# Second cross-attention: square sums of the first key piece taken on ScalarE, and the context scaling of GpSimd moved behind the tree of maxima

## The edit

For the first piece of keys (tiles 0 to 3) ScalarE no longer writes 512 squares per partition in one instruction: it issues eight activations of 64 columns, one for each tile and head, and each also writes the sum of its squares into `n2`. VectorE's first reduction then covers tiles 4 to 7 only. In GpSimd's program, the scaling of the context rows of batch j waits until the tree of maxima of batch j is done, and the powers are issued one batch further ahead around it.

```diff
@@ GpSimd
-                scale_context(0)
                 key_recips(1)
-                for j in range(1, BATCHES):
+                for j in range(BATCHES):
+                    pool.wait_ge(mx_ready, j + 1)
                     scale_context(j)
-                    if j + 1 < BATCHES:
-                        key_recips(j + 1)
+                    if j + 2 < BATCHES:
+                        key_recips(j + 2)
@@ square_keys, ScalarE
-                A.activation(ksq[:, lo:hi, :], ps[:, KB + p % 2, 0:(hi - lo) * P].rearrange("p (k d) -> p k d", d=P),
-                             ACT.Square).then_inc(k_squared, 1)
+                if p == 0:
+                    if j >= 2:
+                        act.wait_ge(krec_ready, j - 1)
+                    for k in range(lo, hi):
+                        for h in range(2):
+                            cols = slice(64 * h, 64 * h + 64)
+                            ins = A.activation(ksq[:, k, cols], ps[:, KB, k * P + 64 * h:k * P + 64 * h + 64], ACT.Square,
+                                               accum_out=n2[:, j % 2, k, h:h + 1])
+                else:
+                    ins = A.activation(ksq[:, lo:hi, :],
+                                       ps[:, KB + p % 2, 0:(hi - lo) * P].rearrange("p (k d) -> p k d", d=P), ACT.Square)
+                ins.then_inc(k_squared, 1)
@@ sum_squares, VectorE
-                lo, hi = HALVES[half]
+                lo, hi = HALVES[half] if half else (4, 8)
```

## The program it belongs to

```python
def rmsnorm(x, gamma):
    norm = jnp.sqrt(jnp.sum(x * x, axis=-1, keepdims=True)) * x.shape[-1] ** (-0.5)
    return x / jnp.maximum(norm, RMS_EPS) * gamma
xn = layernorm(x, ln_x_g, ln_x_b)          # x is the context here
ln = layernorm(latents, ln_l_g, ln_l_b)
q = ln @ Wq.T
kv = jnp.concatenate([xn @ Wkv.T, ln @ Wlkv.T], axis=1)
k, v = (kv[..., :INNER], kv[..., INNER:])
q, k, v = (split_heads(q), split_heads(k), split_heads(v))
qn = rmsnorm(q, qn_g) * SCALE
kn = rmsnorm(k, kn_g)
attn = jnp.einsum('bhid,bhjd->bhij', qn, kn)
attn = jnp.where(full_mask[:, None, None, :], attn, -jnp.finfo(attn.dtype).max)
attn = jax.nn.softmax(attn, axis=-1)
out = jnp.einsum('bhij,bhjd->bhid', attn, v)
```

## Baseline

| | before |
|---|---|
| time, median of 3 | 1212.91 us |
| time of the profiled execution | 1212.72 us |
| span of its profile | 1210.9 us |
| busy: TensorE matmul | 1114.8 us (92%) |
| busy: VectorE | 786.5 us (65%) |
| busy: ScalarE | 555.0 us (46%) |
| busy: GpSimd | 584.4 us (48%) |
| 848 to 896 us, in this stage: TensorE / VectorE / ScalarE / GpSimd busy | 45.38 / 39.97 / 21.18 / 29.58 us of 48 |
| granted TensorE clock, 848 to 896 us | 1.00 |

### Profiler output for the unedited kernel

One profiled execution on the slowest core, in us unless ns is written; L12 is line 12 of the kernel. 1 busy time (PEld: TensorE's weight loads), 2 busy tenths in 40 slices (PEclk: granted clock), 3 DMA queues, 4 the chain that ended last, 5 costly groups with the idle time before them and its releaser, 6 DMA issues. The chain is left out here.

```text
span 1210.9 us, 21258 instructions
## 1 busy us (share of the span) xinstructions
PE 1114.8 (92%) x7203; PEld 868.1 (72%) x7203; DVE 786.5 (65%) x1889; ACT 555.0 (46%) x951; POOL 584.4 (48%) x464
## 2 busy tenths in 40 slices
PE   6999999999999889899978999789999878979997
PEld 4667777777777547656656899678998755758897
DVE  5467776786786457699945889678888634641112
ACT  3587777777776314244433333443443312414431
POOL 5467767766776244157742343675665305320110
PEclk9999999999999899899988999899999879969999
DMA  6153311311220000112102332714543000010110
GB/s 133 41 150 70 81 41 41 81 41 41 67 55 1 1 1 0 43 44 69 35 2 68 76 89 51 166 46 100 125 113 94 22 0 1 1 53 21 50 36 18
DMA packets 115855, 65.54 MB, mean 54 GB/s; under 512 B 91356, under 2 KB 110920, under 8 KB 115784
## 3 DMA queue, kind: packets, MB, share of 16 engines
q1 hardware_dynamic: 115784, 64.62, 22.2%
HBM read 63.86 MB, written 0.52 MB: 53 GB/s over the span
## 5 line engine op out<-in xcount | busy, mean ns | idle before, releaser
L545 POOL TENSOR_TENSOR l_probs_low<-l_probs,l_probs_high 128x512 fp32r<-128x512 f32 x96 | 127.6, 1329 | 130.1 <-ACT l_probs L504 130.1
L503 ACT ACTIVATE l_probs_high<-ps 128x512 fp32r<-128x512 f32 (+1 forms) x208 | 124.7, 600 | 84.1 <-PE ps L398 82.8
L2242 DVE SCALAR_TENSOR_TENSOR X<-ps,gates,X 128x128 f32<-128x128 f32 x328 | 88.3, 341 | 115.0 <-PE ps L2113 114.4
L615 DVE TENSOR_REDUCE l_mx<-ps 128x1 fp32r<-128x1602 f32 x64 | 116.8, 1824 | 64.1 <-PE ps L375 64.1
L643 DVE TENSOR_TENSOR l_probs_low<-l_probs,l_probs_high 128x512 fp32r<-128x512 f32 (+1 forms) x112 | 118.5, 1063 | 27.2 <-ACT l_probs L504 26.9
L2170 ACT ACTIVATE e_hid<-ps,e_b 128x1024 f32<-128x1024 f32 x68 | 75.9, 1116 | 124.3 <-PE ps L2103 124.3
L2113 PEld LDWEIGHTS ps<-e_w,e_hid 128*128 128x128 f32 x1088 | 126.5, 193 | 5.9 <-issue 2.2
L2113 PE MATMUL ps<-e_w,e_hid 128*128 128x128 f32 x1088 | 128.3, 277 | 1.8 <-issue 1.8
L504 ACT ACTIVATE l_probs<-ps 128x512 f32<-128x512 f32 (+1 forms) x208 | 123.9, 596 | 0.0
L1584 POOL TENSOR_TENSOR l_krec<-l_n,nhalf 128x26 f32<-128x26 f32 x16 | 71.6, 4476 | 65.2 <-DVE l_n L1878 65.1
L396 PE MATMUL ps<-l_u_high,l_ctxT_high 97*128 97x512 f32 (+1 forms) x208 | 89.1, 428 | 1.8 <-ACT l_probs L504 0.8
(11 more groups left out here) (355 smaller groups left out, 2461.4 us busy)
## 6 DMA issues: line engine op xcount, KB each, us to landing
l_ctxT<-in_ctxT SPq DMA_DIRECT2D x32, 600.4 KB, 4.6
ctx_nat<-in_ctx SPq DMA_DIRECT2D x16, 576.0 KB
l_ctx<-in_ctx SPq DMA_DIRECT2D x16, 576.0 KB
wide_context<-in_ctx SPq DMA_DIRECT2D x9, 576.0 KB
e_w<-in_w SPq DMA_DIRECT2D x18, 256.0 KB, 3.0
e_w<-in_w SPq DMA_DIRECT2D x64, 64.0 KB, 1.9
e_context<-in_ctx SPq DMA_DIRECT2D x7, 576.0 KB
X<-in_x SPq DMA_DIRECT2D x1, 512.0 KB, 3.8
```

Of the source, the lines that this page charges most:

```text
L503: nc.scalar.activation(ph[0:r, s, :], score, ACT.Exp).then_inc(probs_high, 1)
L545: return nc.gpsimd.tensor_tensor(out, x, high, ALU.subtract)
L615: nc.vector.tensor_reduce(mx[:, b, r:r + 1], ps[:, MAXB:MAXB + 4, :].rearrange("p c n -> p (c n)")[:, 0:CTX + 1], axis=AX.X, op=ALU.max).t ...
L2242: V.scalar_tensor_tensor(out=m.X[:, tile, :], in0=ps[:, bank + tile // 4, (tile % 4) * P:(tile % 4 + 1) * P], scalar=m.gates[:, tile, e:e ...
```

## Forecast, written ahead of the run

TensorE was taken as nearly the limit. A new stall of about 1.4 us a turn over 14 turns, 20 us, plus 2 us for the first two batches, on 1212.9 gave 1235 us; predicted 1234, range 1221 to 1249.

## Measured

About level: a run takes 0.35% more time than it did.

The changed kernel takes 1218.26 us, the median of 11 runs (1215.92 to 1221.30), against 1214.20 us, the median of 11 runs before. The ratio is 1.0035 with a 95% interval from 1.0023 to 1.0047: it is slower by a third of a per cent, about 4 us.

What follows compares the result with a forecast made beforehand.

Steps and rivals of the forecast that it cites:

- What bounds the stage: TensorE nearly the limit, busy 45.38 of 48 us; one regular wait, for the maxima, 0.80 then 0.27 us or less.
- The move on GpSimd gains about 4 us: First maximum takes 1.08 us instead of 1.68 without context scaling beside it: 0.6 us every second turn, 4 us over seven.
- VectorE's shorter reduction gains next to nothing: On VectorE: next to no gain, because the maximum's spread waits for eleven output tiles on TensorE anyway.
- The eight activations take about 2.9 us: ScalarE's first key piece: 0.22 us per square plus an assumed 0.14 for its sum; eight about 2.9 us, formerly 0.6.
- From there to the end: TensorE's third key piece stalls 2.2 or 1.5 us, 0.8 absorbed in the former; about 1.4 a turn, 20 over 14, plus 2.
- The strongest way to the other side: Sums nearly free, squares about 1.2 us, stall within the replaced wait; tree's gain left, about 1209 us; chance of faster 0.05.

Runs made afterwards that it cites:

- the kernel with the filled stall: Changed kernel with the previous batch's first two output tiles (four matmuls) placed between the second and third key piece; 1210.25 us, ratio 0.9971 to before.

## Review

### Why the direction was right and the size about five times too large

The kernel was forecast at 1234 us, some 21 us slower than before, and came out 4 us slower. The main cause of the measured loss is that ScalarE needs 1.72 us instead of 0.60 us for the first key piece, and TensorE's third key piece, which reuses the same PSUM bank, waits for it: 9.7 us in 14 turns where there was no such wait before. With the sums on ScalarE alone, and the context scaling where it was, the kernel took 1217.3 us and its turns were those of the changed kernel (1218.3 us). Of the 1.72 us, 0.68 us are the read-outs of the eight sums (each sum that an activation puts out is fetched by a second instruction): without them, and with VectorE's reduction whole again, the eight squares lasted 1.04 us and the kernel took 1208.9 us, 0.42% less than before.

Step by step:

- **What bounds the stage.** The prediction named TensorE, with the wait for the maxima as its one regular wait. The engine was right: when four output matmuls were put into the new gap, the turns became 0.31 us shorter. The wait for the maxima was the largest, 0.80 us in every second turn, but not the only one: from 800 to 955 us TensorE also waited 0.2 us in each of 13 turns for ScalarE's copy of the output, 2.9 us in all. The sum used only the first.
- **The move on GpSimd gains about 4 us.** The direction was right. Alone the move made 1206.7 us, a ratio of 0.9952 (0.9938 to 0.9965), which is 6 to 7 us. But the 4 us were worked out as 0.6 us in every second turn, and the turns gave about half of that: the first maximum fell from 1448 ns on average to 1088, and twelve steady turns from 135.3 to 133.1 us. The rest came from the ends of the stage, which that estimate left out. There the old order had stretched the first maximum to 2.6 us once, and behind waits of TensorE for the maxima, 1.91 and 3.75 us, its clock was granted at half: 22 output matmuls took 4.23 us near the start and 4.90 us near the end, and with the move alone 2.56 us both times. That the total comes near 4 us is in part luck. Nor is the gain independent of the loss: with the sums on ScalarE, the steady turns are equal with and without the move. The prediction's sum for the changed kernel has this right, as it takes off only the vanished wait and no gain of its own.
- **VectorE's shorter reduction gains next to nothing.** Right in size: when the clamped sums were ready was set by the squares of the last piece or by GpSimd's scaling, not by the length of the reductions. With the sums written elsewhere and the full reduction back, the ratio to before was 1.0040 (1.0025 to 1.0054) against 1.0035 (1.0023 to 1.0047).
- **The eight activations take about 2.9 us.** This step failed. They take 1.72 us. The single durations were guessed well enough for the square, 0.232 us measured against 0.22, and too low for the read-out, 0.218 against 0.14. The error was to add up whole durations: each instruction starts about 0.1 us after the one before it has started, so a square with its read-out costs 0.2 us, and not 0.36 or 0.45. The kernel before showed this overlap already: two squares in a row, 597 and 272 ns, together took 0.77 us and not 0.87. The Trainium skill states on its page "ScalarE: Activation LUTs", in the section "What ACT_TABLE_LOAD costs", that activations back to back overlap by about 93 ns, and that one with immediate scale and bias takes 186 ns plus 0.833 ns for each element. The pair above agrees on the overlap, 0.10 us, and 239 ns for 64 elements, an estimate from that page's figures, is near the 232 measured. For eight squares in a row the same two figures give an estimate of 1.26 us; 1.04 us were measured without the sums, with a mean of 254 ns for each, so small squares overlapped by more than 93 ns here.
- **From there to the end.** The stall was set at 2.2 us in the turns without projections and 1.5 in those with them. It was 1.07 and 0.24 us. Each is 1.1 to 1.3 us less, which is the 1.2 us by which the piece was overestimated. The rest of the chain was right: the vanished wait for the maxima absorbs 0.8 of the 1.07 us, nothing absorbs the 0.24, and the turns lengthened by 0.21 and 0.22 us. The prediction's own sum with the measured piece gives (1.0 - 0.8) us in one turn and 0.3 in the other, about 0.25 a turn; with 14 turns and 2 us at the start that is 5 to 6 us, 1218 to 1219 us. So one mis-sized term carries nearly the whole miss. That the corrected sum lands within 1 us of the measured time is in part luck: in the two profiled executions twelve steady turns cost 3.1 us, the part up to the third turn 3.0, and the last turn gave 1.6 back, and at both ends TensorE's clock has a large share. The range, 1221 to 1249 us, had the term's error 14 times in it, and by the same sum its lower end still stood for a piece of about 1.9 us. (The sum as written ends at 1235 us, the forecast at 1234.)
- **The strongest way to the other side.** It said that if the sums cost almost nothing and the squares took about 1.2 us, the tree's gain would be left, 1209 us. The kernel without the sums is near this case: its squares took 1.04 us, its stall 1.6 us in all, and it took 1208.9 us. But the 4 us of gain were meant as a gain of the turns, and twelve of them gave 2.2 (135.3 to 133.1 us); that the totals agree is luck again.

What each part is worth: on top of the move, the sums on ScalarE cost 10 to 12 us (the medians 1206.7 and 1218.3 differ by 11.6, the ratios by 0.8%). By stretches of the stage, in one profiled execution each, that is 6.2 us up to the third turn, 5.3 us in twelve steady turns (133.1 to 138.4), and 1.6 in the last one. The steady turns are the stall. At the ends much of it is TensorE's clock, which was granted at half there: 26 matmuls of the scores took 5.71 us in the changed kernel against 3.07 with the move alone, 2.6 of the 6.2 us, and 22 output matmuls in the last turn 4.05 against 2.56, 1.5 of the 1.6 us. The clock fell behind waits of TensorE; why it fell in one kernel and not in another stays open.

### What to carry to other kernels

- When small instructions replace a large one on the same engine, count by the distance between starts in a run of small ones, not by the duration of one. The trace before had two squares in a row, and their merged row showed the overlap. A sum output was an instruction of its own here: it doubles the number and adds about 0.08 us each, 0.68 us in eight.
- An engine that is half idle can still be on the path. ScalarE was busy 44% of the stretch from 848 to 896 us, but it gives a PSUM bank back to a TensorE that is busy 95%. Before work is moved to it, look for who waits for that very buffer.
- Measure the parts of a change one by one: here a part that gained 0.5% was bundled with one that lost more. And a gain that comes from two engines' phase, like the place of the context scaling, can vanish by itself when another wait shifts the phase.
- Take the steady turns apart from the ends of a stage. Here the move's 6 to 7 us held only 2.2 us of steady turns, and much of the rest was matmuls at half the clock behind longer waits.

### What the runs showed of the hardware

**VectorE's clamp waits for GpSimd's scaling.** In the changed kernel the scaling of the context runs beside VectorE's sums. The two reductions keep their length, but the clamp, which has both inputs in SBUF, lasts until the scaling ends. Timeline of the changed kernel:

```profile
885.28 1.51 DVE L1881 TENSOR_REDUCE l_n<-l_ksq 128x8 f32<-128x512 f32 x2
885.44 2.28 POOL L1591 TENSOR_TENSOR l_ctx<-l_ctx,ctx_rstd 128x1248 f32<-128x1248 f32 x1 [5.42 <-DVE l_mx L1916]
...
886.83 0.93 DVE L1888 TENSOR_TENSOR l_n<-l_n,l_floor 128x26 f32<-128x26 f32 x1
```

The scaling ends at 887.72 us and the clamp at 887.76, 0.93 us after its start instead of 0.19. The Trainium skill, page "SBUF — State Buffer", section "Who interferes with whom", states that a `tensor_tensor` with both inputs in SBUF contends with a GpSimd instruction that reads SBUF, and that `tensor_reduce` never does on this chip. Both agree with these rows. So the move took the contention away from the first maximum and gave it to the clamp. Behind the clamp there is slack: with the move alone the clamp took 0.51 us instead of 0.19, and the turns were 0.23 us shorter all the same.

**TensorE's granted clock at both ends of the stage differs between kernels that differ by little.** Near the start, the windows show TensorE's busy time and its granted clock, first of the kernel before, then of the changed kernel, then of the kernel with the move alone:

```profile
810.00:815.00 5.00, 4.78 (x30) 0.71 0.06 14
```

```profile
805.00:810.00 5.00, 4.48 (x21) 0.50 0.00 0
```

```profile
805.00:810.00 5.00, 4.58 (x42) 1.00 0.00 0
```

The kernel with the move alone has 1.00 from 810 to 815 us too. The 26 matmuls of the scores of the second batch, in the kernel before and then in the changed kernel:

```profile
800.50 3.07 PE L1625 MATMUL ps<-l_u,l_ctxT 98*128 98x128 f32 x26
```

```profile
806.11 5.71 PE L1625 MATMUL ps<-l_u,l_ctxT 98*128 98x128 f32 x26
```

In the second turn and in the last one, from the fifteenth scaling of the latent scores to the sixteenth, the kernel before has these output matmuls:

```profile
809.27 4.23 PE L1644 MATMUL ps<-l_probs,l_ctx 128*97 128x128 f32 x22
...
957.49 4.90 PE L1644 MATMUL ps<-l_probs,l_ctx 128*97 128x128 f32 x22
```

The kernel with the move alone has these:

```profile
807.99 2.56 PE L1644 MATMUL ps<-l_probs,l_ctx 128*97 128x128 f32 x22
...
951.70 2.56 PE L1644 MATMUL ps<-l_probs,l_ctx 128*97 128x128 f32 x22
```

In the changed kernel TensorE had just waited 0.95 us for the squares and 1.80 us for the whole maximum; in the kernel before it waited only the 1.80 us there and kept its clock, and lost it one turn later, behind 1.91 us of waiting for the maxima. A long wait alone did not do it: before the matmuls at 957.49 us TensorE had waited 3.75 us, before those at 951.70 us 3.04 us, and only the first ran at the lower clock.

Behind the last turn the windows are, first of the changed kernel, then of the kernel with the filled stall:

```profile
980.00:984.00 4.00, 3.43 (x19) 0.71 0.00 0
984.00:988.00 4.00, 1.42 (x7) 0.72 0.00 0
988.00:992.00 4.00, 4.00 (x21) 0.50 0.00 0
```

```profile
975.00:979.00 4.00, 1.82 (x15) 1.00 0.00 0
979.00:983.00 4.00, 3.03 (x26) 1.00 0.00 0
983.00:987.00 4.00, 1.94 (x10) 1.00 0.00 0
```

In the changed kernel the clock falls to the lower level, 1.2 GHz, for two stretches (0.50 from 988 to 992 us), behind waits of TensorE of 1.64 us for VectorE and 2.92 us for ScalarE. The kernel with the filled stall has the same two waits, 1.64 and 2.92 us, and stays at 2.4 GHz up to 987 us. The same 22 and 26 output matmuls took 4.23 and 5.83 us in the first and 2.56 and 3.05 us in the second, 4.5 us less. That is the whole difference of the stretch from the last turn to the next stage, 22.1 against 17.6 us, and it accounts for the part of the 8 us that the turns don't show. Why the clock fell in one and not in the other stays open; no run was made for it, and each kernel has one profiled execution.
